# Fewer program slots in the last attention of a two-layer decoder

## The diff under test

In the last attention alone the six slot numbers become 2 to 3 smaller: the turn of the maxima goes from 6 to 4, the transposed scores from 9 to 7, sums from 15 to 13, the inverse from 16 to 14, values from 17 to 14, its refinement from 17 to 15 and the quotient from 18 to 15. `mix(b)` starts 3 slots earlier, and inside it the projection is one step earlier and everything from the positions on two steps earlier. The first layer keeps its numbers. No operation is added, removed or resized. The steps of ScalarE, VectorE, GpSimd and SyncE in `mix`, cut from the diff here, are renumbered like those of TensorE.

```diff
--- before.py
+++ after.py
@@ -106,21 +106,22 @@
 
 
 
-SHIFT_LAG = 9
-TURN_AT, SUMS_AT, INVERT_AT, VALUES_AT, REFINE_AT, DIVIDE_AT = 6, 15, 16, 17, 17, 18
+
+SHIFT_LAG = (9, 7)
+TURN_AT, SUMS_AT, INVERT_AT, VALUES_AT, REFINE_AT, DIVIDE_AT = (6, 4), (15, 13), (16, 14), (17, 14), (17, 15), (18, 15)
 STACK_HEADS = 2 * NB * HEADS
-OUT_AFTER = HEADS - UNIT + DIVIDE_AT + 1
+OUT_AFTER, CROSS_OUT_AFTER = (HEADS - UNIT + at + 1 for at in DIVIDE_AT)
 UNIT_SLOTS = 6
 FIRST = -14
 UP_LAG = 2
-M0_AT = STACK_HEADS + SHIFT_LAG
+M0_AT = STACK_HEADS + SHIFT_LAG[0]
 L1_AT = M0_AT + NB * E0 + UP_LAG
 PAIRS = HEADS // 2
 LAG = 3
 RING = LAG + 1
 TURNED = 4
 LX_AT = L1_AT + NB * PAIRS
-LAST = LX_AT + HEADS * (NB - 1) + OUT_AFTER + 31
+LAST = LX_AT + HEADS * (NB - 1) + CROSS_OUT_AFTER + 29
 
 
 
@@ -175,7 +176,7 @@
 
 
 def mix_at(b):
-    return LX_AT + HEADS * b + OUT_AFTER
+    return LX_AT + HEADS * b + CROSS_OUT_AFTER
 
 
 def head_of(slot):
@@ -187,10 +188,22 @@
     return None
 
 
+def late_head(slot, more=0):
+
+    for last in (False, True):
+        n = head_of(slot - SHIFT_LAG[last] - more)
+        if n is not None and (n >= STACK_HEADS) == last:
+            return n
+    return None
+
+
 def unit_of(slot, at):
 
-    n = head_of(slot - at)
-    return n // UNIT if n is not None and n % UNIT == 0 else None
+    for last in (False, True):
+        n = head_of(slot - at[last])
+        if n is not None and n % UNIT == 0 and (n >= STACK_HEADS) == last:
+            return n // UNIT
+    return None
 
 
 def stream_of(n):
@@ -864,11 +877,11 @@
                 def mix(b):
                     s = LX * NB + b
                     for t in range(TT):
-                        yield 1 + t
+                        yield t
                         project_out(s, t)
+                    yield 4
+                    normal_transposed(b, 8, X[b])
                     yield 5
-                    normal_transposed(b, 8, X[b])
-                    yield 6
                     wait_weights(pe, "m1")
                     wait_emptied(pe, ("T", b, 8))
                     g = fill(pe, "g", ("r1", b))
@@ -876,14 +889,14 @@
                         last = mm(g[:, t * E1:(t + 1) * E1], XN[b][:, t * P:(t + 1) * P], W["router1"][:, :],
                                   start=True, stop=True)
                     last.then_inc(*filled(("r1", b)))
-                    yield 12
+                    yield 10
                     pe.wait_ge(chosen_ready[b], 2)
                     g = fill(pe, "g", ("pos", b))
                     mm(g[:, 0:E1], const("earlier"), chosen1[b][:, 0, :], start=True, stop=True)
                     mm(g[:, E1:2 * E1], const("later_key")[:, P:2 * P], chosen1[b][:, 0, :], start=True, stop=False)
                     mm(g[:, E1:2 * E1], const("earlier"), chosen1[b][:, 1, :], start=False, stop=True)\
                         .then_inc(*filled(("pos", b)))
-                    yield 15
+                    yield 13
                     pe.wait_ge(dispatch_ready[b], 1)
                     g = fill(pe, "g", ("buf", b))
                     for t in range(TT):
@@ -892,7 +905,7 @@
                     last.then_inc(*filled(("buf", b)))
                     for m in range(5):
                         if m < 4:
-                            yield 16 + 2 * m
+                            yield 14 + 2 * m
                             if m == 0:
                                 wait_emptied(pe, ("buf", b))
                             if b == 0:
@@ -905,7 +918,7 @@
                                     last = mm(g[:, to:to + SLOT], experts1[m][0][:, at:at + P],
                                               BUF[:, e * SLOT:(e + 1) * SLOT], start=True, stop=True)
                             last.then_inc(*filled(("up1", b, m)))
-                        yield 17 + 2 * m
+                        yield 15 + 2 * m
                         if m < 2:
                             pe.wait_ge(dispatch_ready[b], 2)
                             g = fill(pe, "g", ("PWT", b, m))
@@ -926,7 +939,7 @@
                                               experts1[m - 1][1][:, at:at + C], start=f == 0, stop=f == 3)
                             last.then_inc(*filled(("y", b, m - 1)))
                     for t in range(TT):
-                        yield 27 + t
+                        yield 25 + t
                         for m in range(2):
                             wait_emptied(pe, ("PWT", b, m))
                         for m in range(4):
...
@@ -1081,19 +1094,19 @@
                     yield 1
 
                 def mix(b):
-                    yield 5
+                    yield 4
                     tokens_turned(b, 8)
-                    yield 7
+                    yield 6
                     act.wait_ge(logits_shifted[b], 2)
                     fn(expd1[b], shifted1[b], ACT.Exp).then_inc(logits_exp[b], 1)
-                    yield 15
+                    yield 13
                     copied(("buf", b), BUF[:, :], lambda g: g[:, :])
                     for m in range(4):
-                        yield 16 + 2 * m
+                        yield 14 + 2 * m
                         wait_emptied(act, ("up1", b, m))
                         fn(HX[m], HX[m], ACT.Relu).then_inc(hidden_ready, 1)
                         if m < 2:
-                            yield 17 + 2 * m
+                            yield 15 + 2 * m
                             copied(("PWT", b, m), PWT[:, 2 * m:2 * m + 2, :].rearrange("p a b -> p (a b)"),
                                    lambda g: g[:, :])
 
...
```

More of the change, by code:

```diff
@@ L953, in back @@
                         unit_values(unit_of(slot, VALUES_AT))
-                    if head_of(slot - SHIFT_LAG) is not None:
-                        transposed_products(head_of(slot - SHIFT_LAG))
+                    if late_head(slot) is not None:
+                        transposed_products(late_head(slot))
                     if 0 <= slot - M0_AT - UP_LAG < NB * E0:
@@ L1157, in back @@
                         sums_drawn(unit_of(slot, INVERT_AT))
-                    if head_of(slot - SHIFT_LAG) is not None:
-                        head_exponential(head_of(slot - SHIFT_LAG))
+                    if late_head(slot) is not None:
+                        head_exponential(late_head(slot))
                     if unit_of(slot, INVERT_AT) is not None:
@@ L1451, in mix @@
                     measured(b, last)
-                    yield 3
+                    yield 2
                     normalise(b, R[b], X[b]).then_inc(z_ready[b], 1)
-                    yield 6
+                    yield 5
                     g = wait_filled(dve, ("r1", b))
@@ L1459, in mix @@
                     shift(b, shifted1[b], E1)
-                    yield 8
+                    yield 7
                     dve.wait_ge(logits_exp[b], 2)
@@ L1464, in mix @@
                     link(v.tensor_tensor(expd1[b], expd1[b], two[b].unsqueeze(2).to_broadcast([P, TT, E1]), ALU.mult))
-                    yield 9
+                    yield 8
                     chosen(b, expd1[b], E1, onehot1[b], chosen1[b], 2).then_inc(chosen_ready[b], 1)
-                    yield 12
+                    yield 10
                     g = wait_filled(dve, ("pos", b))
@@ L1479, in mix @@
                     last.then_inc(dispatch_ready[b], 1)
-                    yield 13
+                    yield 11
                     dve.wait_ge(dispatch_ready[b], 1)
@@ L1500, in mix @@
                     for t in range(TT):
-                        yield 27 + t
+                        yield 25 + t
                         last = residual_part(("comb", b, t), b, t, X[b])
                     measured(b, last)
-                    yield 30
+                    yield 28
                     normalise(b, R[b], Z[b]).then_inc(final_ready[b], 1)
@@ L1637, in mix @@
                     plus_row(BIASED[b % 2], X[b], "bo").then_inc(bias_ready[b], 1)
-                    yield 2
+                    yield 1
                     inverse_deviation(b)
-                    yield 28
+                    yield 26
                     inverse_deviation(b)
@@ L1681, in front @@
                 def front(slot):
-                    n = head_of(slot - SHIFT_LAG - 1)
+                    n = late_head(slot, 1)
                     if n is not None and stream_of(n) // NB == A1:
@@ L1786, in mix @@
                 def mix(b):
-                    yield 31
+                    yield 29
                     sp.wait_ge(final_ready[b], 1)
@@ L1797, in front @@
                         free = STACK_HEADS - UNIT * (UNIT_SLOTS - g - 1)
-                        if slot == free + SHIFT_LAG:
+                        if slot == free + SHIFT_LAG[0]:
                             sp.wait_ge(head_scores, free)
```

## The computation

```python
scores = jnp.einsum('bhqd,bhkd->bhqk', qh, kh) * scale
attn = jax.nn.softmax(scores, axis=-1)
out = jnp.einsum('bhqk,bhkd->bhqd', attn, vh)
x = layernorm(x + out.transpose(0, 2, 1, 3).reshape(B, LQ, D) @ Wo + bo)
...
probs = softmax(x @ Wr); topk_probs, topk_experts = top_k(probs, 2)
buf = tokens of each expert, at most 40 of each batch entry
h = relu(buf @ W1 + b1); y = h @ W2 + b2
x = layernorm(x + sum of each token's two y, weighted by topk_probs)
```

## The kernel as it stood

| what | value |
|---|---|
| time, median of 3 | 801.45 us (800.23 to 809.0) |
| profiled execution: its own time / its span | 803.99 us / 802.2 us |
| busy in the span: TensorE, its weight loads | 91%, 68% |
| busy: VectorE, ScalarE, GpSimd | 61%, 52%, 36% |
| its last transposed score product starts at | 745.34 us |
| last output projection starts at | 757.49 us |

### Its profile

How to read it: one execution, slowest core, us unless ns; L and a number is a source line. 1 busy time by engine, 2 the same in 40 slices (tenths; PEclk the granted TensorE clock), 3 DMA queues, 4 the chain that set the end, 5 groups by cost and what they waited for, 6 DMA issues and landing times.

```text
span 802.2 us, 16310 instructions
## 1 busy us (share of the span) xinstructions
PE 730.5 (91%) x5812; PEld 543.6 (68%) x5812; DVE 490.9 (61%) x1297; ACT 413.3 (52%) x1047; POOL 289.2 (36%) x395
## 2 busy tenths in 40 slices
PE   7788878999898998999999989989888999999986
PEld 5555556776665765899898967757566455767665
DVE  4678678786967885444543455545455657584653
ACT  2244565656566577644544467555663534454311
POOL 1024346454655666210000036423341644453300
PEclk9998989899999999999999999999998555999999
DMA  9547253342617372000000000001012401000000
GB/s 244 118 110 196 77 119 75 89 105 65 154 42 200 79 205 91 2 0 2 1 1 1 1 1 3 1 2 41 6 36 101 141 21 31 2 1 9 8 8 7
DMA packets 25175, 48.11 MB, mean 60 GB/s; under 512 B 7264, under 2 KB 14192, under 8 KB 25096
## 3 DMA queue, kind: packets, MB, share of 16 engines
q1 hardware_dynamic: 24376, 45.66, 22.5%
q10 hardware_dynamic: 720, 1.41, 0.5%
HBM read 17.49 MB, written 0.52 MB: 22 GB/s over the span
## 4 chain that ended last, share of the span: by engine, by line
PE 66%; DVE 13%; issue 9%; ACT 7%; POOL 2%; SPq 1%; DMA 0%; POOLq 0%; DVEq 0%; ACTq 0%
PE G L546 9%; PE SC L806 7%; PE SC L793 7%; PE SC L736 6%; PE SO L779 4%; PE G L593 4%; PE SC L828 3%; PE G L905 3%; PE SC L710 3%; DVE shift_cols L1509 2%; ACT causal_probs L1121 2%; PE SO L860 2%; PE SM L753 2%; PE G L551 2%; PE G L615 2%
## 5 line engine op out<-in xcount | busy, mean ns | idle before, releaser
L1136 ACT ACTIVATE exps<-SC 128x512 f32<-128x512 f32 x192 | 114.2, 596 | 119.2 <-PE SC L736 118.7
L1509 DVE TENSOR_REDUCE shift_cols<-SC 128x2 f32<-128x512 f32 x192 | 130.0, 685 | 37.2 <-PE SC L710 36.5
L1588 POOL TENSOR_TENSOR rstd<-variance,consts 128x2 f32<-128x2 f32 (+1 forms) x48 | 36.7, 765 | 264.2 <-DVE variance L1201 261.3
L1656 POOL TENSOR_TENSOR VB<-exps 128x256 f32<-128x256 f32 x128 | 95.0, 750 | 66.8 <-ACT exps L1136 66.1
L1110 ACT ACTIVATE hidden<-SC,cols 128x256 f32<-128x256 f32 x128 | 53.6, 471 | 65.4 <-PE SC L793 65.3
L1678 POOL TENSOR_TENSOR causal_probs<-causal_probs,inverse 128x256 f32<-128x256 f32 x64 | 51.6, 827 | 69.0 <-DVE inverse L1522 69.0
L1543 DVE SCALAR_TENSOR_TENSOR R<-SC,small,R 128x128 f32<-128x128 f32 x128 | 39.0, 346 | 54.0 <-PE SC L806 53.3
L1121 ACT ACTIVATE causal_probs<-SC,negmax 128x128 f32<-128x128 f32 (+1 forms) x128 | 52.3, 424 | 37.2 <-DVE negmax L1517 37.0
L806 PEld LDWEIGHTS SC<-ffn_w,hidden 128*128 128x128 f32 x512 | 66.0, 192 | 5.3 <-issue 1.8
L736 PE MATMUL SC<-stacked_q,stacked_k 100*128 100x256 f32 x256 | 66.5, 343 | 1.6 <-ACT exps L1136 1.6
L806 PE MATMUL SC<-ffn_w,hidden 128*128 128x128 f32 x512 | 67.6, 276 | 0.0
(11 more groups left out here) (257 smaller groups left out, 1518.2 us busy)
## 6 DMA issues: line engine op xcount, KB each, us to landing
stacked_k<-k_hi SPq DMA_DIRECT2D x64, 128.0 KB, 2.4
stacked_q<-q_hi SPq DMA_DIRECT2D x64, 128.0 KB, 2.4
ffn_w<-in_ffn_w SPq DMA_DIRECT2D x16, 512.0 KB, 4.5
stacked_k<-k_lo SPq DMA_DIRECT2D x32, 128.0 KB, 2.4
stacked_q<-q_lo SPq DMA_DIRECT2D x32, 128.0 KB, 2.4
packed_k<-U SPq DMA_DIRECT2D x48, 32.0 KB, 1.9
packed_q<-YN SPq DMA_DIRECT2D x48, 32.0 KB, 1.9
a_weights<-in_a_li SPq DMA_DIRECT2D x3, 256.0 KB, 7.4
```

The lines of the kernel that those rows point to most:

```text
L1136: fn(exps[:, n % EXPS, :, :].rearrange("p t q -> p (t q)"), SC[1][:, n % 2, :, :].rearrange("p t q -> p (t q)"), ACT.Exp, scale=ATTENTIONS ...
L1509: v.tensor_reduce(shift_cols[:, n // UNIT % 4, :, n % UNIT], SC[0][:, n % 2, :, :], axis=AX.X, op=ALU.max, negate=True).then_inc(head_max, 1)
L1656: v.tensor_tensor(kept[n % EXPS].rearrange("p t q -> p (t q)"), exps[:, n % EXPS, 0, :], exps[:, n % EXPS, 1, :], ALU.add).then_inc(kept_r ...
```

## A guess before measuring

The prediction took TensorE to set the pace, so only its idle time at fill and drain, 1.7 + 1.9 = 3.6 us, could be won. It counted 2 us: 801.45 - 2 = 799.5 us, range 791 to 807.

## Timing with the edit

The edit cost 3.0% of the run time.

The changed kernel takes 3.0% longer: ratio 1.030 to the kernel before, 95% interval 1.0254 to 1.0347. The medians of ten runs each are 829.55 us (822.44 to 840.85) after and 801.99 us (796.23 to 809.0) before. The medians hold every run; the ratio leaves disturbed runs out. The profiled execution took 823.86 us, with a span of 822.1 us.

The account below looks back on a forecast made before the run.

Parts of the forecast that it names:

- the same products only stand in another order: Middle of the last attention: TensorE is busy throughout, so fewer slots save nothing there, 0 us.
- The rival to slower: Turn directly behind fourth head's scores: TensorE waits 0.72 us per 16 units, 11.5 us, 811 us; slower by over 1%: 0.14.
- The gain of 2 us: Pipeline's fill and drain in the last attention: somewhat over half of TensorE's 3.6 us idle time is won.
- From the last projection to the positions: Last entry, 16.3 us: order hardly gets better, as the fourth expert product stands ahead of the router's needs; no gain.
- the tail behind the positions: From the positions to the end, 28.4 us: one entry's own chain, which renumbering doesn't shorten.
- the clock, which the prediction called an unknown of some us: TensorE's granted clock: a longer or shorter stretch at 0.50 moves the time by some us either way.

## Afterwards

### Why the prediction was wrong

The forecast was 799.5 us, in a range of 791 to 807 us. The change made the kernel 3.0% slower, 829.55 us in the median.

**The main cause.** The shorter lag from a head's first scores to its transposed ones (7 slots for 9) put score products of two heads that follow each other on the same 32 rows of TensorE. With lag 9 the transposed scores of one head and the first scores of another, 10 heads on, start together and take 0.43 us in all at a granted clock of 1.00; with lag 7 they are 8 heads apart, lie on the same rows, and take 0.68 us. Two runs show it from both sides. With all slot numbers of the changed kernel and only the transposed scores moved to the front of their slot, so that the pair lies on other rows, the kernel took 812.59 us, 17 us less than the changed one. With longer lags than before, and the two products 12 heads apart, it took 821.66 us, where the same side job with the lags of before, 10 heads apart, took 807.79 us. So the conflict is worth 11 us (1.4 points of the ratio, from 1.030 to 1.0159) to 17 us (by the medians) of a loss that is 24 us by the ratio and 28 us by the medians. Not all of that is the products' own time, an estimated 13 us for the changed kernel's 56 pairs at 0.23 us more each at full clock: the granted clock from the first score product of the last attention to the end was 0.84 before, 0.82 in the changed kernel and 0.86 with the pair on other rows, and whether the conflict lowered it isn't shown.

**The step that failed** is the premise that in a busy stretch "the same products only stand in another order", and so take the same time. The order isn't free: two heads' score products took 0.68 us in the new order for 0.43 us in the old one. TensorE was busy for all of 10 us in the middle of the last attention before, but part of that was two products at once, and the new order gave it up. The rows of two products that start in the same 0.01 us were in the trace of the kernel before; the prediction read busy time as work.

**The rival to slower** was named with the wrong mechanism. It said that the turn would stand directly behind the fourth head's scores and wait for the maxima up to 11.5 us, for 811 us. It stands one slot further on, behind the next unit's first head. The waits came as foretold in kind: 8.3 us in 10 waits. But they were not the main cause. With the turn at the end of its slot they fell to 1.5 us, and the kernel still took 828.38 us; with the same wait alone added to the kernel before, of which 2.9 us showed, it took 807.86 us, a ratio of 1.0071.

**The gain of 2 us** by filling idle time didn't show: from the first score product of the last attention to the end TensorE was idle for 23.7 us after, for 18.5 us before. From the last projection to the positions it is 14.6 us after (789.86 - 775.30) for 16.3 us before: a gain of 1.7 us, where the prediction gave nothing. But the projection itself comes 17.8 us later, and the tail behind the positions, taken as fixed, grew from 28.4 us to 32.2 us (822.1 - 789.9). It grew mostly by the clock: a window from 800 to 820 us has a granted clock of 0.81, and two of the last entry's four expert products took 3.67 and 3.68 us in place of 2.00 us. So the clock, which the prediction called an unknown of some us, went the bad way by about 3 us in the tail.

**What stays open.** With the conflict gone and the changed kernel's slot numbers kept, 1.6% are left, 12.7 us. About 0.5% is what the side job's renumbering costs alone (807.79 us). The rest goes with lags that seem tight in several places: with one slot more and no conflict the turn's waits went, but the projection waited 5.2 us for the quotient, and the kernel took 816.32 us. How the rest divides among turn, sums, quotient and clock wasn't separated.

### What to carry to other kernels

When narrow products of different origin follow each other on TensorE, look for rows that start in the same instant: that overlap is part of the speed, and a lag in a software pipeline chooses, modulo the number of row groups, which rows meet. Before changing a lag, work out which two products become neighbours; here 10, 9 and 7 heads apart ran together and 8 and 12 did not. And a list of waits can name a real wait that isn't the cause: take it away on the chip before believing it.

### What the hardware showed that was not expected

Two score products on 31 and 32 rows, issued one behind the other from different parts of the program, overlapped almost fully: 0.43 us for both at a granted clock of 1.00, against 0.68 us on the same rows, where one of them takes 0.35 us. No semaphore, no idle row and no share of busy time shows the difference; only starts do.

Delaying the side job of the changed kernel by one slot, which took away the projection's wait for the quotient, made it slower still, 839.05 us, at a mean granted clock of 0.903 in its profiled execution for 0.923. That so small a reordering goes with a lower clock wasn't expected, and why it does isn't shown here.
